# A hybrid network in one launch: loads split over two queues, taps joined inside the norm, the centred residual formed by products, and more zero products

### What is the reference?

```python
x = hidden                                   # (8, 512, 128), one of the 8 per core
x = x + delta_rule(layernorm(x))             # conv, chunked delta rule (chunks of 32), FIR taps, gate, Wo
x = x + ffn(layernorm(x))                    # the same ffn twice, see below
x = x + causal_attention(layernorm(x))       # 16 heads of 8
x = x + ffn(layernorm(x))
x = x + band_attention(layernorm(x))         # window of 16, with one global token
x = x + moe(layernorm(x))                    # 8 experts, top 2
x = x + window_attention(layernorm(x))       # windows of 64 and strided global tokens
x = x + moe(layernorm(x))

def layernorm(x):
    m, v = x.mean(-1), x.var(-1)
    return (x - m) / sqrt(v + 1e-5)

def ffn(h):
    y = rmsnorm(h + rope_attention(h) @ Wo) * w1
    out = y + shared_experts(y) + routed_experts(y)   # 8 experts, top 2
    return rmsnorm(out) * w2
```

### What does the change do?

Norms after an ffn (`causal`, `band`), after causal attention (`ffn1`) and after window attention (`moe1`) are "folded": the centring product of the old residual and the products of the stage's output with a centred output weight accumulate in one bank, and the norm starts from that bank. The barrier ahead of those four norms and ahead of both route parts is gone. In the ffn, `h` is added by a product with the identity in PSUM. Three of four output products move into the attention loop. `center` and two more loads are issued on ScalarE's queue, and the taps are joined within the first norm. ScalarE runs one Square on a tiny tile ahead of the first norm. Zero products are added, in the scan as well.

```diff
-                eng.drain().then_inc(part_done, 1)
-                eng.wait_ge(part_done, 4 * (n + 1))
+                if not joined(n):
+                    eng.drain().then_inc(part_done, 1)
+                    eng.wait_ge(part_done, 4 * barriers(n))
...
+        FOLDED = ("ffn1", "moe1", "causal", "band")
+        def joined(n):
+            nxt = parts[n + 1] if n + 1 < len(parts) else (None, None)
+            return nxt[1] == "route" or (nxt[1] == "norm" and nxt[0] in FOLDED)
+        def centered_in(kind):
+            return six[1] if kind in FOLDED else mi
...
-        FILL_SOLVE, FILL_MIX, FILL_KEYS = (3, 5), (3, 10, 8, 5), 9
-        FILL_X, FILL_SQUARE, FILL_INVERSE, FILL_SCALE = 0, 2, 3, 2
+        FILL_START = 10
+        FILL_SOLVE, FILL_MIX, FILL_KEYS = (6, 9, 9, 3, 2), (3, 17, 18, 8, 3, 3, 2), 9
+        FILL_FIRST, FILL_STATE = 1, 3
+        FILL_X, FILL_SQUARE, FILL_INVERSE, FILL_SCALE = 0, 3, 5, 4
+        FILL_TAIL, FILL_ROUTE, FILL_ROPE = (3, 3, 3), (3, 4, 5, 7), (3, 4)
+        OUT_STEPS = (2, 6, 17)
...
# loads: center, mean_all and ident leave SyncE's queue, de_w comes forward
-            load(center[:, :], "center", loaded_norm)
-            load(mean_all[:, :], "mean_all", loaded_norm)
-            load(ident[:, :], "ident", loaded_norm)
-            load(taps.rearrange("p a b c -> p (a b c)"), "de_taps", loaded_solve)
+            load(taps.rearrange("p a b c -> p (a b c)"), "de_taps", loaded_taps)
+            load(dw["de_w"], "de_w", loaded_taps)
...
+            act.dma_start(center[:, :], dram["center"]).then_inc(loaded_center, 16)
+            act.dma_start(mean_all[:, :], dram["mean_all"]).then_inc(loaded_norm, 16)
+            act.dma_start(ident[:, :], dram["ident"]).then_inc(loaded_norm, 16)
             act.wait_ge(prepared, 1)
+            f(rs_t[:, 0:1], eps[1e-5][:, :], ACT.Square)
...
# the norm, TensorE
-                mm(mi[:, :], center[:, :], xT[:, :]).then_inc(sig["centered"], 1)
+                if kind not in FOLDED:
+                    fill(FILL_X)
+                    mm(mi[:, :], center[:, :], xT[:, :]).then_inc(sig["centered"], 1)
+                pe.wait_ge(loaded_norm, n_norm)
...
# the norm, VectorE
+                dve.tensor_copy(hc[:, :], centered_in(kind)).then_inc(sig["ln_copied"], 1)
+                if kind == "delta":
+                    join_taps()
...
# the output products of rope and causal attention
                 def project_out(g):
                     if g == 0:
                         pe.wait_ge(*due("max_done", UNITS))
+                        if kind == "rope":
+                            mm(six[0], ident[:, :], h, stop=False)
+                        else:
+                            mm(six[1], center[:, :], xT[:, :], stop=False)
+                            pe.wait_ge(wo_centered, 1)
                     pe.wait_ge(*due("cn_ready", g + 1))
+                    if kind != "rope":
+                        m = mm(six[1], centered_wo[pre][:, g, :], cn[:, g, :], start=False, stop=(g == G - 1))
+                        if g == G - 1:
+                            m.then_inc(sig["centered"], 1)
...
+                    if u - UNITS in OUT_STEPS:
+                        project_out(OUT_STEPS.index(u - UNITS))
                 weigh_values(G * steps // 2 - 1)
-                for g in range(G - 1):
-                    project_out(g)
                 sum_weights(G - 1)
+                fill(FILL_TAIL[0])
                 spread_sums(G - 1)
+                fill(FILL_TAIL[1])
                 project_out(G - 1)
+                fill(FILL_TAIL[2])
...
# the end of route, TensorE; then VectorE and GpSimd
                 norm_sums(1)
+                mm(six[1], center[:, :], xT[:, :], stop=False)
                 norm_spread(1)
+                fill(FILL_TAIL[1])
+                pe.wait_ge(*due("r2_ready", 1))
+                mm(six[1], center[:, :], r2, start=False).then_inc(sig["centered"], 1)
...
+                dve.wait_ge(*due("r2_ready", 1))
+                dve.tensor_tensor(xT[:, :], xT[:, :], r2, ALU.add)
...
-            def route(kind):
-                pool.wait_ge(*due("r2_ready", 1))
-                pool.tensor_tensor(xT[:, :], xT[:, :], r2, ALU.add)
...
# the scan
+                    for _ in range(FILL_FIRST):
+                        mm(banks[:, 4, P:L], zeros_b[:, 0:P], zeros_b[:, P:L], start=False, stop=False)
                     pe.wait_ge(*due("u2_ready", i + 1))
                     mm(su, kt_all[r, t, :], u2[r, t % 2, :], start=False, stop=False).then_inc(sig["su_ready"], 1)
+                    for _ in range(FILL_STATE):
+                        mm(banks[:, 0, P:L], zeros_b[:, 0:P], zeros_b[:, P:L])
...
# new, VectorE
+            def center_output(pre, n):
+                wo = w[pre + "_wo"].rearrange("p (g n) -> p g n", g=G)
+                dve.tensor_reduce(wo_mean, wo, AX.X, ALU.add).then_inc(wo_summed, 1)
+                dve.wait_ge(wo_summed, n)
+                dve.scalar_tensor_tensor(centered_wo[pre], bc(wo_mean, 2, P), -1.0 / P, wo, ALU.mult, ALU.add)\
+                    .then_inc(wo_centered, 1)
```

More of the change, by code:

```diff
@@ L238 @@
         va_ready=1, p_ready=32, cs_ready=4, km_pool=8),
[L239 removed]
+    "route": dict(xf_ready=1, var_ready=2, rstd_ready=2, gate_ready=1, mid_ready=4, wT_ps=1, wbc_ready=8, expert_done=8, inverse_step=6,
         inverse_ready=2, fl_ready=1, gate_step=19, w_ready=1, glu_done=4, wT_ready=1, hw_ready=8, y2_ready=1,
@@ L434, in hybrid_network @@
         cl_m, cl_c, cl_o = W.take(H), W.take(2), W.take(1)
+        centered_wo = {"cb": Arena(work, 13100).take(G, P)}
+        wo_mean = Arena(work, 13100 + G * P).take(G)
         W = Arena(work)
@@ L452, in hybrid_network @@
         negtop = W.take(2, 1)
+        centered_wo["wi"] = W.take(G, P)
         W = Arena(work, stage_temps)
@@ L500, in due @@
             return sig[name], counted.get(name, 0) + n
-        solve_loads = ["de_w", "de_wb", "head_sel", "level0_T", "levels", "de_fir"]
-        mix_loads = [k for k in (*early, *dw) if k not in solve_loads]
-        n_norm, n_solve, n_mix = 16 * 4, 16 * (len(solve_loads) + 1), 16 * len(mix_loads)
+        solve_loads = ["de_wb", "head_sel", "level0_T", "levels", "de_fir"]
+        mix_loads = [k for k in (*early, *dw) if k not in solve_loads and k != "de_w"]
+        n_center, n_norm, n_taps, n_solve, n_mix = 16 * 2, 16 * 2, 16 * 2, 16 * len(solve_loads), 16 * len(mix_loads)
         n_late = 16 * (len(LATE_CONSTS) + len(MASKS) + len(names))
@@ L513, in hybrid_network @@
             elif s[:3] == "ffn":
-                parts += [("rope", "attend"), ("rope", "route")]
+                parts += [("rope", "attend"), (s, "route")]
             elif s[:3] == "moe":
@@ L518, in hybrid_network, with barriers @@
                 parts.append((s, "attend"))
+        FOLDED = ("ffn1", "moe1", "causal", "band")
+        def joined(n):
+            nxt = parts[n + 1] if n + 1 < len(parts) else (None, None)
+            return nxt[1] == "route" or (nxt[1] == "norm" and nxt[0] in FOLDED)
+        def barriers(n):
+            return sum(not joined(i) for i in range(n + 1))
+        def centered_in(kind):
+            return six[1] if kind in FOLDED else mi
         MOE_DIFF = 15
@@ L631, in _ @@
                 load(w[k], k, loaded_late)
-            sp.wait_ge(part_done, 4 * (1 + max(n for n, p in enumerate(parts) if p[1] == "route")))
+            sp.wait_ge(part_done, 4 * barriers(parts.index(("band", "norm"))))
             load(mo_down, "mo_down", down_loaded)
-            sp.wait_ge(part_done, 4 * len(parts))
+            sp.wait_ge(part_done, 4 * barriers(len(parts) - 1))
             sp.dma_start(out, xT[:, :]).then_inc(stored, 16)
@@ L694, in attend @@
                     mm(six[2][0:64, :], w["ff_wc"], h).then_inc(sig["rope_in"], 1)
+                    fill(FILL_ROPE[0], cx)
                     pe.wait_ge(*due("kvc_done", 1))
@@ L705, in project @@
                     if kind == "rope":
+                        if i == 0:
+                            fill(FILL_ROPE[1], cx)
                         pe.wait_ge(*due("rope_done", key + 1))
@@ L797, in project_out @@
                         pe.wait_ge(*due("max_done", UNITS))
-                    pe.wait_ge(*due("cn_ready", g + 1))
-                    m = mm(six[0], w[pre + "_wo"][:, g * P:(g + 1) * P], cn[:, g, :], start=(g == 0), stop=(g == G - 1))
+                        if kind == "rope":
[3 more added lines that the diff above has]
+                            pe.wait_ge(wo_centered, 1)
+                    pe.wait_ge(*due("cn_ready", g + 1))
+                    if kind != "rope":
+                        m = mm(six[1], centered_wo[pre][:, g, :], cn[:, g, :], start=False, stop=(g == G - 1))
+                        if g == G - 1:
+                            m.then_inc(sig["centered"], 1)
+                    m = mm(six[0], w[pre + "_wo"][:, g * P:(g + 1) * P], cn[:, g, :], start=(g == 0 and kind != "rope"),
```

(39 more changed lines are left out.)

30 lines of the change are left out of this document (20 added, 10 removed).

### What did one profiled run look like?

The page is one execution under the profiler, slowest core; times in us unless marked ns, Lnnn a source line. Parts: engine busy times, 40 slices in busy tenths (PEclk is TensorE's granted clock), DMA queues, the critical chain, the costliest instruction groups (busy, mean ns, idle before and its releaser), DMA issues.

```text
span 941.5 us, 9898 instructions; the slowest of 8 cores (932.2 to 941.5 us)
## 1 busy us (share of the span) xinstructions
PE 837.7 (89%) x3779; PEld 447.6 (48%) x3779; DVE 446.3 (47%) x883; ACT 327.0 (35%) x497; POOL 100.5 (11%) x119
## 2 busy tenths in 40 slices
PE   5888888978999888998999888999999989789998
PEld 2577844433444434563444343565444445543443
DVE  1165522144983444762688253553433237824322
ACT  1353211212466304443445521543402255424121
POOL 0074500013000002000100000100100033100000
PEclk9877955777999898999899988998899997979999
DMA  7930000000000000000000001100000000000000
GB/s 192 277 119 1 1 1 1 0 1 0 1 1 1 0 1 0 2 1 1 1 0 1 1 1 42 48 1 1 1 0 1 0 1 1 2 0 1 0 1 11
DMA packets 10404, 16.79 MB, mean 18 GB/s; under 512 B 3890, under 2 KB 6964, under 8 KB 9844
## 3 DMA queue, kind: packets, MB, share of 16 engines
q1 hardware_dynamic: 10356, 16.16, 5.8%
HBM read 15.89 MB, written 0.26 MB: 17 GB/s over the span
## 4 chain that ended last, share of the span: by engine, by line
PE 64%; DVE 12%; issue 5%; ACT 4%; POOL 2%; POOLq 0%; ACTq 0%; DVEq 0%; PEldq 0%
PE banks L642 60%; DVE work L1591 5%; ACT work L2014 1%; ACT L2014 1%; PE banks L786 1%; POOL work L2407 1%; PE banks L746 1%; POOL km L2458 1%; ACT sq L2014 1%; PE banks L677 1%; PE banks L792 0%; DVE delta L1921 0%; PE banks L662 0%; POOLq L605 0%; DVE hT L1469 0%
## 5 line engine op out<-in xcount | busy, mean ns | idle before, releaser
L2014 ACT ACTIVATE work<-banks 128x512 f32<-128x512 f32 (+8 forms) x266 | 176.1, 680 | 286.9 <-PE banks L642 280.0
L642 PE MATMUL banks<-work,weights 128*128 128x512 f32 (+3 forms) x440 | 218.2, 625 | 6.2 <-DVE work L1801 2.3
L642 PE MATMUL banks<-delta 128*128 128x128 f32 (+7 forms) x700 | 121.9, 361 | 19.8 <-DVE delta L1921 5.9
L642 PEld LDWEIGHTS banks<-work,weights 128*128 128x128 f32 (+2 forms) x440 | 82.4, 197 | 107.8 <-issue 90.3
L1591 DVE TENSOR_REDUCE work<-banks 128x1 f32<-128x512 f32 (+3 forms) x192 | 113.3, 621 | 28.7 <-PE banks L642 27.5
L642 PEld LDWEIGHTS banks<-delta 128*128 128x128 f32 (+2 forms) x700 | 92.2, 224 | 48.3 <-issue 28.1
L642 PE MATMUL banks<-km,qs 128*128 128x512 f32 (+5 forms) x224 | 95.1, 451 | 7.8 <-DVE work L1591 2.7
L1859 DVE TENSOR_TENSOR work<-work,banks 128x512 f32<-128x512 f32 x64 | 44.0, 688 | 100.5 <-ACT work L2014 76.9
L642 PE MATMUL banks<-hT,weights 128*128 128x512 f32 x156 | 83.0, 644 | 2.8 <-POOLq L605 1.7
L642 PE MATMUL banks<-qa,km 128*128 128x512 f32 (+5 forms) x256 | 72.0, 374 | 0.4
L642 PE MATMUL banks<-work 128*32 128x512 f32 (+8 forms) x778 | 68.7, 412 | 2.7 <-ACT work L2014 2.6
(11 more groups left out here) (259 smaller groups left out, 794.5 us busy)
## 6 DMA issues: line engine op xcount, KB each, us to landing
weights<-in_mo_gate SPq DMA_DIRECT2D x1, 2048.0 KB
weights<-in_mo_up SPq DMA_DIRECT2D x1, 2048.0 KB
weights<-in_mo_down SPq DMA_DIRECT2D x1, 2048.0 KB, 7.7
weights<-in_ff_w SPq DMA_DIRECT2D x1, 1024.0 KB
delta<-in_de_taps SPq DMA_DIRECT2D x1, 768.0 KB, 6.6
delta<-in_levels SPq DMA_DIRECT2D x1, 320.0 KB, 6.2
delta<-in_band_qk SPq DMA_DIRECT2D x1, 320.0 KB
delta<-in_band_kq SPq DMA_DIRECT2D x1, 320.0 KB
```

The costliest lines, as they stand in the source:

```text
L642: return pe.matmul(o, lhsT, rhs, start=start, stop=stop, skip_group_check=True)
L2014: return act.activation(o, i, fn, **k)
```

### How long did it take before?

| | |
|---|---|
| median of 3 runs | 942.34 us (940.28 to 953.14) |
| the profiled execution | 943.32 us |
| its span on the slowest core | 941.5 us (cores 932.2 to 941.5) |
| mean granted TensorE clock, by core | 0.891 to 0.901 of full |
| TensorE busy | 837.7 us (89%) |
| VectorE, ScalarE, GpSimd busy | 446.3, 327.0, 100.5 us |
| zero products | 247 |
| granted clock in 40 slices | 9877955777999898999899988998899997979999 |

### What happened to the run time?

Slower: a run takes 0.93% more time than it did.

The kernel after took 955.49 us (median of 21 runs) against 943.77 us before (median of 21), a ratio of 1.0093 with a 95% interval of 1.0071 to 1.0115; in this document every ratio leaves out executions in which one die was disturbed by a lower granted clock, and every median takes in all executions. The predicted 907 us, a ratio of about 0.96, was on the wrong side. On another chip the same two kernels stood at 1.0023 (1.0002 to 1.0044); on neither was the kernel faster. Twelve executions of the kernel after stand behind the ratio of 1.0093. In six of them the slowest core had a mean granted clock of 0.910 to 0.916 and the kernel took 953.87 to 957.82 us; in the other six it had 0.920 to 0.935, and the kernel took 944.40 to 949.94 us. The profiled execution, 946.34 us, is one of the latter.

The account below looks back on a forecast made before the run. TensorE was taken to bound the kernel, at a reduced clock in the first quarter. Clock 22 us, boundaries 9 (added products' 2 and moved products' 2 cancelling) and start 4 gave 35 us, so 907 us, range 887 to 926.

Parts of the forecast that it names:

- The clock in the scan: Scan, half of solve, mix: zero products fill TensorE's waits, lifting clocks of 0.50, 0.59, 0.74; 16 us of 66 us returned.
- strongest way to the other side: Scan stays at 0.50, zero products outlast waits: 13 us lost; solve, mix add 10; about 955 us; within 2%: 0.12.
- The folded boundaries: Four folded places about 1.9 us each, two joined routes about 0.8 each: 9 us; added products cost 2, moved ones return 2.
- The start: Ahead of the scan: table load 1.28 us and taps 1.76 us leave the chain, split loads maybe 1 us; 4 us.
- The clock elsewhere: Outside scan, solve's half and mix: full clock returns 6 us, together with their 16 us making 22 us.

### Why was the prediction wrong?

The main cause of the measured outcome: the four zero products that the change adds to each chunk of the scan (the sequence of 16 chunks through TensorE and VectorE) lengthened the scan from 44.7 to 65.6 us, 1.30 us in each chunk, on every core. With these products alone taken out of the changed kernel, and on one chip with it, the time fell from 946.88 to 930.01 us and the ratio to the kernel before from 1.0023 to 0.9836. Put alone into the kernel before, they lengthened its scan to 65.7 us in the same way. Which of the four costs how much was not varied.

**The clock in the scan: the step that failed.** The prediction read granted clocks of 0.50, 0.59 and 0.74 in scan, solve and mix, supposed that filled waits would lift all three, and credited 16 us for them. That the scan would leave 0.50 is the step that failed, and half of that credit hangs on it: of the 66 us that it counted as time at the lower level, 33 are the scan's. In the solve's half the clock rose to 0.77 and in the mix to 0.83. In the scan it stayed at 0.50 with TensorE busy for 65.17 of 65.60 us, against 38.34 of 44.70 us before. With and without the scan's zero products the level came back within about 3 us of the scan's end. With the gap ahead of the scan filled as well, the level there, 0.81, held for 3 to 22 us into the scan, and fell. Why it falls in the scan is not shown. The Trainium skill, "TensorE: Matmul & The Clock Gate", Part 1, says that activity releases the throttle. By that rule the filled scan should have come to the full clock; the trace shows 0.50, and the measurement decides. The prediction also took the time at the lower level outside these three stretches for about as much again, 66 us; core 0 was at 0.50 for 204.8 us in all, so it was about 139 us, twice that.

**The waits that were not there.** Without a higher clock, the question is only whether the zero products fit. They did not. The one ahead of the state product follows real products that at 0.50 already end 0.74 us after the other operand is there. The three behind it hold TensorE for 0.67 us after the state is ready, where the next product began 0.05 us after it before. The prediction had this mechanism, as its strongest way to the other side, at 0.8 us a chunk and 13 us; it measured 1.30 us and 20.9 us. The error was in the weight given to it, 0.12 for all outcomes within 2%. The time of that other way, 955 us, is close to the measured 955.49 us by luck: it supposed that solve and mix would lose 10 us as well, and they gained, and 955.49 is the middle of executions from 944.40 to 1009.12 us.

**The folded boundaries: mis-sized.** In a folded boundary the next norm's centring is added up from products of the stage's output, and the barrier is gone. Forecast: 9 us, less 2 for added products, plus 2 for moved ones. Behind an ffn the boundary got shorter: from the end of the stage's last operation to the end of the norm it took 5.45 us (medians) instead of 9.19 behind ffn0 and 8.09 behind ffn1. GpSimd's addition of 1.26 us left the path, and the centring product left in it takes 1.12 us instead of 2.07. Part of that is the clock's: before, every core was at 0.50 for 6.8 to 10.2 us there, after, none. With the fold but the old counts of zero products the boundary behind ffn0 took 5.45 us on seven cores, whose clock held, and that behind ffn1 7.67 us on the five cores whose clock fell. Behind causal attention the fold costs: the stretch grew from 82.05 to 85.11 us, and with the fold of this one norm undone it took 82.63 us. The reason is the price of an added product. The prediction put ten of them at 0.2 us each; one takes 0.86 us, as TensorE has no idle time there. Four of them in the loop cost 3.44 us where the boundary gives 1.99 us back, and the zero products of the attention's tail, now next to those of the norm, make the norm 1.0 us longer. Without them the stretch was still 84.1 us on a core whose clock held, and 85.8 us on seven whose clock fell. All folds, loads and joined parts together, with the old counts of zero products, gave a ratio of 1.0024 (0.9968 to 1.0081).

**The start: right in its sum, partly by luck.** Forecast 4 us, for the table load of 1.28 us, the taps' product of 1.76 us and 1 us of loads; the scan begins 4.5 us earlier. But the first norm ends where it did, at 15.2 us after 15.1 us (median cores), since `ident`, third on ScalarE's queue, landed at about 9.5 us and TensorE waited 2.89 us for it: the table load and the split loads show no gain. All of it lies between that norm and the scan, 99.9 us instead of 104.6 us (medians): there the taps' product is gone and the mean granted clock rose from 0.81 to 0.93. With the old counts of zero products the two cores without a stretch at 0.81 took 100.3 and 102.0 us, so that the structure alone seems to give most of it.

**The clock elsewhere: right in kind, smaller in size.** Outside scan and start the change gained 12.7 us (3.6, 1.7, 6.4 and 4.2, less 3.1 and 0.1). Behind ffn0's norm the structure alone, with the old zero products, gave 1.1 us in the mean and the full change 9.2 us, so the zero products are the larger part of that. The forecast credited 22 us for the clock with the scan in it.

The sum of what was measured in the traces is -4.5 + 20.9 - 12.7 = +3.7 us in the mean core, about 0.4%. The measured ratio of the result, 1.0093, is more than that. It goes with the granted clock: the six executions behind it with 0.920 to 0.935 on the slowest core took 944.40 to 949.94 us, the six with 0.910 to 0.916 took 953.87 to 957.82 us. No trace of the latter was kept, so at what level and in which stretch they lost the time is not shown.

### What carries over to other kernels?

A zero product is free only in a wait that is longer than the product at the clock granted there, so read both from the stretch itself. At 0.50 a product takes about twice the time, as the centring product does: 2.07 against 1.13 us. A busy share of 99% did not bring the higher clock here, so try the fills of one such chain alone before tuning the rest with it. When a fold saves a boundary, price its added products by the pitch of the same shape on a busy TensorE, here 0.86 us for 128x512 in fp32. Fills that stood in the wait that it removes can delay the next step, but here the clock fell on seven of eight cores without them, so try both.

### What did the runs show of the hardware that was not expected?

- A granted clock of 0.50 for the whole scan of 65.6 us, while TensorE was busy for 99% of it.
- A third level, 0.81, beside 0.50 and 1.00. On one chip it came up in the traces of all four kernels run there, for 94 to 316 us a core in the one without the scan's zero products; on another the same kernel had at most 15 us a core and was 1.6% faster than the kernel before. The same source thus stood at 973.94 and 930.01 us in the median.
- This level came and went on pairs of cores (0 and 1, 2 and 3, 4 and 5, 6 and 7), not on dies. In the trace of the changed kernel without the scan's zero products, cores 0 and 1 were at 0.81 from about 552 to 713 us, cores 2 and 3 of the same die not at all behind 185 us; cores 4 and 5 from 310 to about 470 us and again from 555 to 715 us, cores 6 and 7 of their die from 323 to 483 us and not at all behind it. In the traces of the kernels before and after, all eight cores worked through the whole span, TensorE 89% and 93% busy on the slowest, and none was at 0.81. The Trainium skill, "TensorE: Matmul & The Clock Gate", Part 1, says that the limiter takes the whole die to 13/16 once a third core on it runs dense matmuls and holds it while the load lasts. In both points the traces here differ, and the measurement decides; no run varies the number of cores.
- At 0.81 four chunks of the scan with four zero products each (10.75 us) take as long as four at 0.50 without them (10.86 us): the higher level, held by fills at this price, gains nothing. What chunks without zero products take at 0.81, no run shows.
- Behind the two ffns the clock was at 0.50 for 6.8 to 10.2 us on every core of the kernel before, and on none after the change, which added zero products there. With the fold but the old counts of zero products it held behind ffn0 on seven cores and fell behind ffn1 on five.
